# Dense to routed: the 32-expert feed-forward stage computed for the four chosen experts of each row

### What does this kernel compute?

```python
x = x + _L0_xattn_ref(_layernorm(x), ctx_512, ...)   # attention 1: 16 heads, causal, plus cross attention
x = x + _L0_ffn_ref(_layernorm(x), ...)              # feed-forward 1
x = x + _L1_xattn_ref(_layernorm(x), ctx_512, ...)   # attention 2: cross attention
x = x + _L1_ffn_ref(_layernorm(x), ...)              # feed-forward 2: top 2 of 8 experts

def _L0_ffn_ref(hidden_states, ...):                 # H = 128, I = 64, E = 32, TOP_K = 4
    tokens = hidden_states.reshape(-1, H)
    topk_idx, topk_w = _route(tokens, router_weight, router_bias)  # best 2 of 4 groups, then best 4 experts
    gate_vals = jax.nn.silu(jnp.einsum('th,eih->tei', tokens, gate_w))
    up_vals = jnp.einsum('th,eih->tei', tokens, up_w)
    expert_out = jnp.einsum('tei,ehi->teh', gate_vals * up_vals, down_w)
    sel = jnp.take_along_axis(expert_out, topk_idx[:, :, None], axis=1)
    mixed = (sel * topk_w[:, :, None]).sum(1).reshape(hidden_states.shape)
    sg = jax.nn.silu(jnp.einsum('bsh,ih->bsi', hidden_states, shared_gate_w))
    su = jnp.einsum('bsh,ih->bsi', hidden_states, shared_up_w)
    return mixed + jnp.einsum('bsi,hi->bsh', sg * su, shared_down_w)
```

### What was edited?

Feed-forward 1 becomes routed, as feed-forward 2 is. The dense units, the spreading of weights and the chunk loop are gone. In attention 1, each sequence's finished rows are normalized by ScalarE, turned and scored by TensorE through the misc bank (FX, FR), and routed by VectorE in nine parts per two sequences; a third use of the bank (FK) counts rows per expert. GpSimd scatters every row four times, with its weights, into a DRAM table of 816-byte rows. After attention 1 the shared expert runs by itself in 8 chunks (10 pipeline steps), then 160 tiles of 128 rows run as 80 pairs: load, turn, one gate-and-up matmul, silu, product, turn, down, scale. GpSimd scatters the tile's outputs to DRAM, 159 indirect DMAs. The four results of a row are loaded per sequence ahead of attention 2 and inside it, added two and two by GpSimd, and added to X by VectorE. Weights, the table of context keys and small tables move to other buffers and times; the 17884 KB fill is replaced by blocks of zeros behind each expert's rows, 32 for feed-forward 1 and 8 for feed-forward 2, and one more block for each table. The diff, cut to its core:

```diff
+TILES0 = (B * T * K0 + E0 * (P - 1)) // P
+ST0 = TILES0 + TILES0 % 2
...
+PAIRS0 = ST0 // 2
...
+OWN_PLAN = {(4, "a"): ("FX", -4), (4, "b"): ("FR", -4), (0, "a"): ("K", 0), (0, "b"): ("O", -4), (1, "a"): ("M", -2), (1, "b"): ("Y0", -3),
...
-    sp.dma_start(xs_dram.rearrange("(a p) c -> p a c", p=P),
-                 yu[:, 0:ROW].unsqueeze(1).broadcast_to([P, E1 * NT + PADS, ROW])).then_inc(S.xs_filled, 16)
...
+    sp.wait_ge(G.ends_ready, 1)
+    for e in range(E0):
+        end = sp.value_load(ends0[0:1, e:e + 1], min_val=0, max_val=E0 * REGION0 - P)
+        sp.dma_start(xs0_dram[bass.ds(end, P), :], zeros[:, 0:ROW0]).then_inc(G.filled, 16)
...
+    sp.wait_ge(G.te_ready, 1)
+    for landed in G.scattered:
+        sp.wait_ge(landed, 8 * K0 * NT)
+    sp.wait_ge(G.filled, 16 * (E0 + 2))
+    for i in range(ST0):
+        row = sp.value_load(row_of0[0:1, i:i + 1], min_val=0, max_val=E0 * REGION0)
+        at_least(sp, G.x_taken, (i - NBUF0) // 2 + 1)
+        at_least(sp, G.meta_ready, (i - NBUF0) // 4 + 1)
+        sp.dma_start(tile_x0[:, i % NBUF0, :], xs0_dram[bass.ds(row, P), :]).then_inc(G.tile_in[i % NBUF0], 16)
+        if i == ST0 // 2:
+            sp.dma_start(KC[0:SROWS, :, :].rearrange("p j n -> p (j n)"), kc_scr[1]).then_inc(kc_in, 16)
...
+    def load_rows(b):
+        for k in range(2):
+            sp.dma_start(rows_y[b % 2][k].rearrange("p (n x) -> p n x", n=2),
+                         y0_rows[2 * k:2 * k + 2, :, 2 * b:2 * b + 2, :].rearrange("n p i c -> p n (i c)")).then_inc(G.rows_in[b % 2], 16)
...
+    sp.wait_ge(G.y_full, ST0 // 2)
     sp.dma_start(w_gu_s, t["w_gu1"]).then_inc(w1_in, 16)
     sp.dma_start(w_dn_s, t["w_dn1"]).then_inc(w1_in, 16)
...
+        if alive(s + 4):
+            sp.wait_ge(G.summed, s + 3)
+            load_rows(s + 4)
...
+        for b in scatter0_batches(s):
+            pool.wait_ge(G.pos_ready, chunk0_of(b)[0] + 1)
+            at_least(pool, G.scattered[b % 2], 16 * 2 * K0 * (b // 2))
+            for i in (2 * b, 2 * b + 1):
+                for n in range(K0):
+                    where = bass.IndirectOffsetOnAxis(ap=slot_no0[:, i % RING, n:n + 1], axis=0)
+                    pool.indirect_dma_start(out=xs0_dram, out_offset=where, in_=xr[:, i % RING, :], in_offset=None)\
+                        .then_inc(G.scattered[b % 2], 16)
...
+    for i in range(TILES0):
+        g, k = i // 4, i % 4
+        pool.wait_ge((G.first_y, G.second_y)[i % 2], i // 2 + 1)
+        where = bass.IndirectOffsetOnAxis(ap=meta_i0[:, g % 2, k:k + 1], axis=0)
+        pool.indirect_dma_start(out=y0_dram, out_offset=where, in_=tile_y0[:, i % NBUF0, :], in_offset=None)\
+            .then_inc(G.written[i % NBUF0], 16)
...
+    def add_rows(b):
+        pool.wait_ge(G.rows_in[b % 2], 32 * (b // 2 + 1))
+        one, two = rows_y[b % 2]
+        pool.tensor_tensor(one, one, two, ALU.add).then_inc(G.half_sum, 1)
...
+    def small_rows(b):
+        act.wait_ge(G.shift_ready, b + 1)
+        at_least(act, G.scattered[b % 2], 16 * 2 * K0 * (b // 2 - RING // 4 + 1))
+        for i in (2 * b, 2 * b + 1):
+            last = act.activation(xr[:, i % RING, 0:C], X[:, i, :], ACT.Identity, bias=shift_all[:, i:i + 1],
+                                  scale=rstd_all[:, i:i + 1])
+        last.then_inc(G.xn_ready, 1)
...
+    def shared_step(j):
+        if j < NCH:
+            at_least(act, G.sh_turned, j)
+            for k in range(CT):
+                i = CT * j + k
+                last = act.activation(sh_xn[:, P * k:P * k + P], X[:, i, :], ACT.Identity, bias=shift_all[:, i:i + 1],
+                                      scale=rstd_all[:, i:i + 1])
+            last.then_inc(G.sh_xn, 1)
+        if 0 < j <= NCH:
+            act.wait_ge(G.sh_up, j)
+            at_least(act, G.sh_h, j - 1)
+            act.activation(sh_s, nat_ps[0][:, :], ACT.Silu).then_inc(G.sh_s, 1)
+        if j < NCH:
+            act.wait_ge(G.sh_turned, j + 1)
+            at_least(act, G.sh_up, j)
+            act.activation(sh_xt, tr_ps[j % 2][:, :], ACT.Copy).then_inc(G.sh_xt, 1)
...
+    def small_first(p):
+        i = 2 * p
+        act.wait_ge(G.y_full, p + 1)
+        act.wait_ge(G.meta_ready, i // 4 + 1)
+        at_least(act, G.written[i % NBUF0], 16 * (i // NBUF0))
+        act.activation(tile_y0[:, i % NBUF0, :], pv_ps[0][:, 0:P], ACT.Identity,
+                       scale=tile_w0[:, (i // 4) % 2, i % 4:i % 4 + 1]).then_inc(G.first_y, 1)
...
+    def small_route(c, part):
+        bs = CHUNKS0[c]
+        nt, t0 = 2 * len(bs), 2 * bs[0]
...
+        elif part in (1, 2):
+            half = nt * G0 // 2
+            for g in range((part - 1) * half, part * half):
+                last = dve.max(top_g[:, g, :], biased[:, g // G0, per * (g % G0):per * (g % G0) + per])
...
+            dve.wait_ge(O.misc_full, OWN_USE["FK", c] + 1)
+            g_link(dve.tensor_tensor(slot0[:, 0:nt, :], misc[:, 0:nt * E0].rearrange("p (t e) -> p t e", e=E0),
+                                     base0_[:, :].unsqueeze(1).broadcast_to([P, nt, E0]), ALU.add))
+            dve.tensor_tensor(base0_[:, :], base0_[:, :], misc[:, CT * E0:CT * E0 + E0], ALU.add).then_inc(O.misc_free, 1)
+            dve.wait_ge(O.misc_free, OWN_USE["FK", c] + 1)
...
+    def small_meta(g):
+        i0, q0 = 4 * g, 4 * g % NBUF0
+        for i in range(i0, i0 + 4):
+            dve.wait_ge(G.tile_in[i % NBUF0], 16 * (i // NBUF0 + 1))
+            at_least(dve, G.written[i % NBUF0], 16 * (i // NBUF0))
...
+        dve.tensor_tensor(meta_i0[:, g % 2, :], place_f, dump0[:, i0:i0 + 4], ALU.max).then_inc(G.meta_ready, 1)
...
+    for p in range(PAIRS0 + 2):
+        if p < PAIRS0:
+            dve.wait_ge(G.s_ready, p + 1)
+            dve.wait_ge(G.up_full, p + 1)
+            at_least(dve, G.ht_full, p - 1)
+            dve.tensor_tensor(tile_h0[:, p % 2, :].rearrange("p (k n) -> p k n", k=2),
+                              tile_s0[:, p % 2, :].rearrange("p (k n) -> p k n", k=2),
+                              nat_ps[p % 2][:, 0:2 * P].rearrange("p (k v n) -> p k v n", k=2, v=2)[:, :, 1, :], ALU.mult).then_inc(G.h_ready, 1)
+        if p > 1:
+            small_second(p - 2)
+        if p % 2 == 0 and p < PAIRS0:
+            small_meta(p // 2)
...
+    def add_sum(b):
+        dve.wait_ge(G.half_sum, b + 1)
+        rows = rows_y[b % 2][0].rearrange("p (n i c) -> p n i c", n=2, i=2)
+        x2 = X[:, 2 * b:2 * b + 2, :]
+        g_link(dve.tensor_tensor(x2, x2, rows[:, 0, :, :], ALU.add))
+        dve.tensor_tensor(x2, x2, rows[:, 1, :, :], ALU.add).then_inc(G.summed, 1)
...
+        elif e == "FX":
+            pe.wait_ge(G.xn_ready, b + 1)
+            for i in range(2):
+                last = pe.transpose(misc[:, P * i:P * i + P], xr[:, (2 * b + i) % RING, 0:C], identf[:, :])
+        elif e == "FR":
+            for i in range(2):
+                last = pe.matmul(misc[:, E0 * i:E0 * i + E0], xt_r[:, P * i:P * i + P], w_router0[:, :], start=True, stop=True)
+        elif e == "FK":
+            n = 2 * len(CHUNKS0[b])
+            pe.wait_ge(G.sel_ready, b + 1)
+            pe.matmul(misc[:, 0:E0 * n], tri[:, :], sel_b[:, 0:E0 * n], start=True, stop=False, skip_group_check=True)
+            for d in range(1, n):
+                pe.matmul(misc[:, E0 * d:E0 * n], ones[:, :], sel_b[:, 0:E0 * (n - d)], start=False, stop=False,
+                          skip_group_check=True)
+            for j in range(n):
...
+    def shared_step(j):
+        if j < NCH:
+            pe.wait_ge(G.sh_xn, j + 1)
+            at_least(pe, G.sh_xt, j - 1)
+            for k in range(CT):
+                last = pe.transpose(tr_ps[j % 2][:, P * k:P * k + P], sh_xn[:, P * k:P * k + P], identf[:, :])
+            last.then_inc(G.sh_turned, 1)
+        if 0 < j <= NCH:
+            pe.wait_ge(G.sh_xt, j)
+            at_least(pe, G.sh_s, j - 1)
+            pe.matmul(nat_ps[0][:, :], w_sh[0], sh_xt, start=True, stop=True)
+            at_least(pe, G.sh_h, j - 1)
+            pe.matmul(nat_ps[1][:, :], w_sh[1], sh_xt, start=True, stop=True).then_inc(G.sh_up, 1)
+        if j > 1:
+            c = j - 2
+            pe.wait_ge(G.sh_h, c + 1)
+            for k in range(CT):
+                last = pe.matmul(pv_ps[c % 2][:, P * k:P * k + P], sh_h[:, P * k:P * k + P], wd_sh, start=True, stop=True)
+            last.then_inc(G.sh_y, 1)
...
+    def small_down(p, es):
+        pe.wait_ge(G.ht_copied, p + 1)
+        at_least(pe, G.first_y, p)
+        at_least(pe, G.second_y, p)
+        for k, e in enumerate(es):
+            last = pe.matmul((pv_ps[0], misc)[k][:, 0:P], tile_ht0[:, p % 2, P * k:P * k + P],
+                             w_dn2[:, bass.ds(e, 1), :].rearrange("p a n -> p (a n)"), start=True, stop=True)
+        last.then_inc(G.y_full, 1)
...
+    for p in range(PAIRS0 + 2):
+        if p < PAIRS0:
+            pe.wait_ge(G.x_copied, p + 1)
+            at_least(pe, G.h_ready, p - 1)
+            for k, done in enumerate((G.gate_full, G.up_full)):
```

(78 more changed lines are left out.)

701 lines of the change are left out of this document (393 added, 308 removed).

### What did one profiled run look like?

How to read it: one execution, slowest core, us unless ns; L and a number is a source line. 1 busy time by engine, 2 the same in 40 slices (tenths; PEclk the granted TensorE clock), 3 DMA queues, 4 the chain that set the end, 5 groups by cost and what they waited for, 6 DMA issues and landing times. The chain is left out here.

```text
span 1401.2 us, 22564 instructions
## 1 busy us (share of the span) xinstructions
PE 1175.8 (84%) x6971; PEld 677.3 (48%) x6991; DVE 843.4 (60%) x2567; ACT 502.6 (36%) x1000; POOL 346.7 (25%) x540
## 2 busy tenths in 40 slices
PE   5269999999998599999999999477767459999993
PEld 4146666666664244444444444234434226666662
DVE  2266767676762577667667664467766635555554
ACT  2115555555555123323323322143333123333331
POOL 2323232423310000000000000334665633232321
PEclk9989999999999699999999999699888579999997
DMA  7976545444430998000000000011111111111115
GB/s 184 216 212 177 125 93 116 99 110 102 108 72 2 268 286 271 1 1 0 0 1 0 0 0 1 24 48 37 55 55 50 36 42 42 42 42 42 42 42 189
DMA packets 118160, 113.29 MB, mean 81 GB/s; under 512 B 14960, under 2 KB 109936, under 8 KB 115552
## 3 DMA queue, kind: packets, MB, share of 16 engines
q1 hardware_dynamic: 113728, 102.80, 29.2%
q0 software_dynamic: 4320, 9.12, 1.9%
HBM read 49.72 MB, written 54.69 MB: 75 GB/s over the span
## 5 line engine op out<-in xcount | busy, mean ns | idle before, releaser
L880 ACT ACTIVATE region<-bank 128x512 f32<-128x512 f32 x136 | 81.2, 597 | 237.6 <-PE bank L1648 237.5
L1224 DVE TENSOR_TENSOR region<-region,bank 128x512 f32<-128x512 f32 x136 | 93.5, 687 | 112.3 <-PE bank L1651 99.7
L846 ACT ACTIVATE region<-bank 128x512 f32<-128x512 f32 x256 | 139.1, 596 | 61.2 <-PE bank L1515 60.8
L1660 PE MATMUL bank<-region 128*128 128x512 f32 x272 | 140.6, 598 | 6.6 <-DVE region L1232 3.5
L1648 PE MATMUL bank<-region 128*128 128x512 f32 x272 | 140.9, 600 | 1.0 <-ACT region L871 0.8
L1651 PE MATMUL bank<-region 128*128 128x512 f32 x272 | 139.5, 594 | 0.0
L686 POOL TENSOR_SCALAR var_e<-mv 128x2 f32<-128x2 f32 (+1 forms) x40 | 8.9, 223 | 513.2 <-DVE mv L1009 513.2
L1054 DVE TENSOR_REDUCE nmax<-bank 128x2 f32<-128x512 f32 x128 | 88.1, 688 | 54.6 <-PE bank L1488 54.1
L776 POOL DMA_INDIRECT y_dram<-region,meta_i x71 | 68.0, 958 | 179.5 <-ACT region L967 176.1
L1417 DVE COPY region<-bank 128x512 f32<-128x512 f32 x71 | 49.1, 692 | 80.9 <-PE bank L1820 80.9
L1229 DVE TENSOR_TENSOR region<-region,bank 128x512 f32<-128x512 f32 x128 | 88.0, 688 | 13.0
(11 more groups left out here) (263 smaller groups left out, 2366.5 us busy)
## 6 DMA issues: line engine op xcount, KB each, us to landing
xs_dram<-yu SPq DMA_DIRECT2D x1, 17884.0 KB, 71.0
region<-own_q_scr SPq DMA_DIRECT2D x16, 768.0 KB, 5.9
region<-kc_scr SPq DMA_DIRECT2D x2, 3072.0 KB, 50.9
own_q_scr<-q_parts SPq DMA_DIRECT2D x32, 192.0 KB, 2.8
region<-own_k_scr SPq DMA_DIRECT2D x32, 192.0 KB, 5.6
region<-q_parts SPq DMA_DIRECT2D x96, 64.0 KB, 2.5
region<-xs_dram SPq DMA_DIRECT2D x71, 68.0 KB, 1.8
own_q_scr<-q_parts SPq DMA_DIRECT2D x32, 128.0 KB, 2.8
```

The lines of the kernel that those rows point to most:

```text
L846: act.activation(PR_OWN[u % 4][:, i, :], tr_ps[i][:, :], ACT.Exp, scale=SCALE).then_inc(O.probs[i], 1)
L880: act.activation(hid_s[:, slot, :], gate_ps[slot][:, :], ACT.Silu).then_inc(f.s_ready, 1)
L1224: dve.tensor_tensor(hid_t[:, slot, :], hid_s[:, slot, :], up_ps[slot][:, :], ALU.mult)\
L1660: pe.matmul(y_ps[:, :], w_down, hid_h[:, 1 - slot, :], start=(u == 1), stop=(u == units))\
```

### How long did it take before?

| what | before |
|---|---|
| time, median of 3 runs | 1403.94 us |
| the profiled execution's own time, and its span | 1403.03 us, 1401.2 us |
| TensorE busy (matmul) | 1175.8 us (84%) |
| VectorE busy | 843.4 us (60%) |
| ScalarE busy | 502.6 us (36%) |
| GpSimd busy | 346.7 us (25%) |
| last add of attention 1 to X | starts at 455.81 us |
| first gate matmul of feed-forward 1 | starts at 476.14 us |
| DMA of 17884 KB that fills the DRAM table of feed-forward 2 | 71.0 us, issued at 456.84 us |
| granted TensorE clock, mean | 0.938 |

### What did the forecast say?

The prediction took TensorE to bound the kernel where the change acts. Removing 439 us, adding 378 us and giving back 29 us in attention 2 left a net gain of 32 us: 1372 us, 8 times in 10 between 1300 and 1440.

### Did it help?

Run time went up by 5.4%.

The kernel after takes 1479.45 us (median of 4 runs, 1473.33 to 1488.88); the kernel before, run beside it on the same chip, 1403.19 us. The ratio is 1.0539, with a 95% interval of 1.0515 to 1.0563: 76 us slower, where 32 us faster had been forecast. The profiled execution after has a span of 1476.7 us.

A forecast was written before the change was run, and what follows sets the result against it.

The forecast's parts named there:

- The dense stage goes, 439 us: Feed-forward 1: 136 dense units take 415 us; with routing ahead and 4 us behind, about 439 us go.
- Attention 1 takes the routing for 2.5 us per sequence, 40 us: Attention 1: added VectorE work 5.5 us, TensorE 1 us and shared-bank stalls cost 2.5 us per sequence, 40 us in all.
- The last group's routing and the shared expert, 12 and 53 us: After attention 1: uncovered routing of the last sequence, 12 us; shared expert, ten steps of about 5.3 us, 53 us.
- 80 pairs at 3.1 us, 248 us, not bound by TensorE: Pair loop: matmul passes take 1.1 us, GpSimd's two indirect DMAs 2.5 us; a pair 3.1 us, 80 pairs 248 us.
- the strongest way to end slower: Pair loop: the scatter, landing, metadata and output round paces pairs at 4.0 us, adding 72 us, ending at 1444 us.
- Filling, draining and reloading, 25 us: Feed-forward 1: filling, draining, reloading results and the key table's load amid the pairs cost 25 us.
- Attention 2 becomes 29 us longer: Attention 2: adding of results comes ahead of scatters on the chain, 1.8 us for each of 16 sequences, 29 us.

### Why was the prediction wrong?

The main cause of the slower time is twofold. In attention 1, which TensorE bounds, TensorE came to wait behind VectorE's choice and counting of experts; and in the pair loop it ran at half clock, with the round of scatter, landing and metadata as the next limit close behind. Moving the counting a sequence later won 31 us; added matmuls in each pair, which brought the clock back, and reading the metadata further ahead won 38 us; all of them together brought the kernel from 1479.45 to 1412.85 us, 67 of the 76 us that the change cost. Some 30 us of what attention 1 took beyond the forecast stay unexplained.

The forecast was 439 us less for the dense stage, 378 us more for what replaces it and 29 us more in attention 2: 32 us faster. Point by point, with the traces beside it:

- **The dense stage goes, 439 us.** Right but for 8 us: from the last add of attention 1 to attention 2's first transpose it was 430.9 us, all of which is gone.
- **Attention 1 takes the routing for 2.5 us per sequence, 40 us.** This is the first step that failed: it took 96.8 us. The forecast priced the added work and allowed little for its order. VectorE's work was as forecast, 5.4 us more per sequence against 5.5; TensorE's was put at 1 us per sequence and was about 3, the slower clock included. Two sequences went from 45.6 to 59.5 us; TensorE's busy time in them rose by 6.3 us (the added turns, scores and counts, and slower matmuls), and its idle time by 7.6 us. The trace names most of the idle time: in one such pair of sequences 3.73 us before the count matmuls, then 2.38 us until VectorE has taken the counts out of the shared bank. Moving the counting a sequence later took 26 us out of attention 1. The amount of VectorE's work was not what mattered: dropping 3.5 us of it per two sequences (with the counting already later) left the time at 1449.3 against 1448.2 us. Nor did the half clock by itself: with 32 matmuls in the wait the granted clock rose from 0.90-0.93 to 0.93-0.97, and the time stayed at 1479.2 us. A part of this cost is not explained: with the counting later a sequence still takes 27.4 us instead of 22.8, the whole of attention 1 is still 70 us longer where 40 were allowed, and spreading the choice of experts over three slots shifted the wait to the neighbouring sequence and won nothing.
- **The last group's routing and the shared expert, 12 and 53 us.** From the last add to the first pair's turn it is 75.5 us, 10 us more. In it VectorE waits 11.06 us for a small GpSimd operation (the reciprocal deviation of the last rows) that stands behind a run of indirect DMAs in GpSimd's order; no run shows that these 10 us come from it.
- **80 pairs at 3.1 us, 248 us, not bound by TensorE.** This is the second step that failed. The pairs took 282.3 us from the first turn to the last output. That TensorE doesn't bind was read from eight passes in 1.1 us, a row of feed-forward 2, where the granted clock was 0.90, and the sum left out a pair's four turns. In the pair loop the granted clock is 0.50: gate and up take 1.22 us, down 1.22 us, and two pairs of turns some 0.64 us each, 3.7 us with overlaps that bring it to 3.3 us, at 97 of 100 us busy. With six filling matmuls per pair the clock rose to 0.90-0.94, the same eight matmuls took 0.61, 0.71, 0.38 and 0.41 us, 2.1 us in all, and a pair went from 3.46 to 3.23 us over the whole loop; with the metadata read further ahead as well, to 2.94. The round of scatter, landing and metadata, which the forecast named as the strongest way to end slower, was thus real, but as the second limit and not at 4.0 us. GpSimd's two scatters, at 2.5 us, by which the forecast set the pace, were not yet the limit: in the run with 2.94 us per pair GpSimd still waited 8.2 of 50 us for outputs.
- **Filling, draining and reloading, 25 us.** From the last output to attention 2's first transpose it is 29.3 us, of which 16.14 us is a wait for results that were issued behind 6 MB of weights. The key table's load falls together with a pause of TensorE of 12.3 us in the middle of the pairs; the forecast had it here, the 282.3 us above hold it, and no run was made without it. Taking the weights out of the way shortened the entry to 16.7 us but lengthened attention 2 by 14.5 us; the kernel took 1488.6 us.
- **Attention 2 becomes 29 us longer.** It became 23.2 us longer, about the size. The forecast put it on the adding of results; the trace shows a lower granted clock in its first 100 us (0.67 where they had 0.84 before) beside it, and no run separated the two.

The misses are 57 us in attention 1 and 57 us in feed-forward 1 (8 less removed, 10 before the pairs, 34 in them, 4 at the entry), less 6 us in attention 2: together the 107 us between the forecast's 32 us gain and the traces' 75 us loss.

### What carries over to other kernels?

Work that is moved into a stage which one engine bounds is priced by the waits that it puts into that engine's static order, not by its length: look for each place where the bound engine must wait for a result of the new chain, and put that place late enough that the chain has ended. Before a matmul time is carried from one stage to another, look at the granted clock of both stages: the pair loop here sat at the lower level to its end, and TensorE was the bound, although its work took only 2.1 us per pair once the clock was back. Where a fix lifts one limit, read at once what the engines wait for next; here lifting the first limit of the pair loop moved a pair only from 3.46 to 3.23 us before the second one held it.

### What did the runs show of the hardware?

- A loop in which TensorE is busy 97.24 of 100 us stayed at a granted clock of 0.50 for some 260 us, to its end. Its matmuls are 128-column and single-precision ones, four of the eight in a pair turns, each with a weight load (74.6 us of weight loads in 100 us). Six 256-column bf16 matmuls more per pair lifted the clock to 0.90 and 0.94; the down matmul went from 458 to about 300 ns. The Trainium skill, "TensorE: Matmul & The Clock Gate", section "Part 1: The HAM clock gate (the "warmup" mystery)", says that the gate follows how busy the array has been; in this trace a busy share of 97% by the profile went with the lower level, so that share alone doesn't tell the level here.
- A regained clock need not give time: in attention 1 the clock rose from 0.90 to 0.93 (300 to 400 us) and from 0.93 to 0.97 (200 to 300 us), and the kernel was 0.2 us faster, no difference; TensorE's wait for the counts in the shared bank rose from 13.3 to 17.1 us.
- Two loads of results of 256 KB each that were issued 3.3 us or later after two loads of 4 and 2 MB on the same queue were waited for until 935.8 us, 21 us after the first of the loads was issued.
